# Layer-1 expert routing compared in 16-bit tables, half slots in two column groups, result rows in two banks

### What is the reference?

```python
gout = x @ Wgate + bgate
topv, topi = jax.lax.top_k(gout, K)                  # K = 2 of E = 8
topw = jax.nn.softmax(topv, axis=-1)
combine = jnp.sum(jax.nn.one_hot(topi, E, dtype=x.dtype) * topw[..., None], axis=-2)
x1 = jnp.einsum('bsh,ehf->bsef', x, W1) + b1         # H = 128, F = 256
x2 = jnp.einsum('bsh,ehf->bsef', x, W2) + b2
z = x1 * x2
g = jnp.einsum('bsef,efg->bseg', z, Wg) + bg
o = g * jax.nn.sigmoid(g) * (jnp.einsum('bsef,efg->bseg', z, Wl) + bl)
y = jnp.einsum('bsef,efh->bseh', o, W3) + b3
return jnp.einsum('bse,bseh->bsh', combine, y)
```

### What does the change do?

Constant tables `rows_of_lo` (0 to 127, each 32 times) and `rows_of_hi` (0 to 35) are written by GpSimd during layer 0. The comparisons read and write 16-bit values; `is_lo` is made by two instructions, with the choices innermost, and the choice's number is multiplied into `held` instead. The arithmetic after the inverse is shorter. The prefix sum stands earlier in TensorE's program. Two expert weight sets instead of three are loaded before the first gathered rows are waited for. The matmuls of half slots use two groups of 64 weight columns instead of four of 32. From tile 19 on, result rows alternate between banks 5 and 7.

```diff
-        slot, lo, hi = sb("slot", [P, 2, T]), sb("lo", [P, 2, T]), sb("hi", [P, 2, T])
+        slot, lo, hi = sb("slot", [P, 2, T]), sb("lo", [P, 2, T], BF16), sb("hi", [P, 2, T], BF16)
+        rows_of_lo, rows_of_hi = sb("rows_of_lo", [P, P, 2 * T], BF16), sb("rows_of_hi", [P, J1, 2 * T], BF16)
...
-        is_lo = sb("is_lo", [P, 2 * T, P], BF16)
-        held = sb("held", [P, 2 * T, 2, J1], BF16)
+        is_lo = sb("is_lo", [P, P, 2 * T], BF16)
+        held, in_column = sb("held", [P, 2, J1, 2 * T], BF16), sb("in_column", [P, J1, 2 * T], BF16)
...
+        def y_bank(k):
+
+            return bank[7 if k % 2 and k >= 19 else 5]
...
-                if n == 3:
+                if n == 2:
                     for g in range(3):
                         sp.wait_ge(s_xg[g], 16)
...
+                if n == FFN0_AFTER:
+                    pool.wait_ge(s_cb, 16)
+                    pool.tensor_copy(rows_of_lo[:], cbf("iota", P).unsqueeze(2).broadcast_to([P, P, 2 * T])).then_inc(s_tables, 1)
+                    pool.tensor_copy(rows_of_hi[:], cbf("iota", J1).unsqueeze(2).broadcast_to([P, J1, 2 * T])).then_inc(s_tables, 1)
...
-            act.activation(held[:, :, 1, :], held[:, :, 0, :], ACT.Copy, scale=c("part", 1)).then_inc(s_ids, 1)
+            act.activation(held[:, 1], in_column[:], ACT.Copy, scale=c("part", 1)).then_inc(s_ids, 1)
...
                 for i in range(2 * T):
-                    pe.wait_ge(s_islo, i + 1)
-                    mm = pe.matmul(inverse_bank[:, 0:2 * J1], is_lo[:, i, :], held[:, i, :, :], start=(i == 0), stop=(i == 2 * T - 1))
+                    if i % T == 0:
+                        pe.wait_ge(s_islo, i // T + 1)
+                    mm = pe.matmul(inverse_bank[:, 0:2 * J1], is_lo[:, :, i], held[:, :, :, i], start=(i == 0), stop=(i == 2 * T - 1))
...
             queries(0)
+            prefix(1)
             keys_values(5)
             sum_kv(4)
             keys_values(6)
-            prefix(1)
             sum_kv(5)
...
-                groups_ = [(0, P)] if width == P else [(32 * g, 32 * g + 32) for g in range(4)]
+                groups_ = [(0, P)] if width == P else [(0, HALF), (HALF, P)]
...
                     if k >= 3:
-                        pe.wait_ge(t_ysb, k - 2)
+                        pe.wait_ge(t_ysb, k - (3 if k >= 19 else 2))
                     for at, width, j in UNITS[k - 2][1]:
                         for a in range(2):
-                            mm = pe.matmul(bank[5][0:width, 2 * at:2 * at + P], oT2[:, (k - 2) % 2, a, at:at + width], weights(expert_of(j), P * a, P),
+                            mm = pe.matmul(y_bank(k)[0:width, 2 * at:2 * at + P], oT2[:, (k - 2) % 2, a, at:at + width], weights(expert_of(j), P * a, P),
...
-                shape = [P, n, width]
+                shape = [P, width, n]
                 hi_n = hi[:].rearrange("p k t -> p (k t)")
-                tt(held[:, :, 0, :], c("iota_j", width).unsqueeze(1).broadcast_to(shape), hi_n[:, 0:n].unsqueeze(2).broadcast_to(shape), ALU.is_equal)
+                dve.wait_ge(s_tables, 2)
+                tt(in_column[:], rows_of_hi[:], hi_n.unsqueeze(1).broadcast_to(shape), ALU.is_equal)
                 dve.sem_inc(s_dveset, 1)
+                own.mark(dve.tensor_tensor(held[:, 0], in_column[:], cbf("row", n).unsqueeze(1).broadcast_to(shape), ALU.mult))
...
-                for i in range(2 * T):
-                    dve.tensor_scalar(is_lo[:, i, :], cbf("iota", P), lo_n[:, i:i + 1], float(i + 1), ALU.is_equal, ALU.mult).then_inc(s_islo, 1)
+                for k in range(2):
+                    rows = slice(T * k, T * k + T)
+                    dve.tensor_tensor(is_lo[:, :, rows], rows_of_lo[:, :, rows], lo_n[:, rows].unsqueeze(1).broadcast_to([P, P, T]), ALU.is_equal).then_inc(s_islo, 1)
...
                 dve.wait_ge(s_inv, 1)
-                ts(once[:], bank[4][:, 0:J1], 1.0, ALU.max)
-                own(dve.reciprocal(share[:], once[:]))
-                stt(share[:], bank[4][:, J1:2 * J1], 1.0 / P, share[:], ALU.add, ALU.mult)
-                stt(from1[:], share[:], float(2 * T), once[:], ALU.mult, ALU.add)
+                own(dve.tensor_copy(number[:], bank[4][:, 0:J1]))
+                stt(from1[:], bank[4][:, J1:2 * J1], float(2 * T), number[:], ALU.mult, ALU.add)
                 dve.sem_inc(s_route, 1)
-                ts(rocc[:], bank[4][:, 0:J1], 1.0, ALU.is_ge)
+                stt(ra[:], bank[4][:, J1:2 * J1], float(2 * T), number[:], ALU.mult, ALU.add)
+                ts(rocc[:], number[:], 1.0, ALU.is_ge)
...
+                if k == J1:
+                    rows_ready(k)
                 if 1 <= k <= J1:
...
-                if 2 <= k <= J1 + 1:
-                    dve.wait_ge(t_y, k - 1)
...
+                if 2 <= k <= J1 + 1 and k != J1:
+                    rows_ready(k)
```

More of the change, by code:

```diff
@@ L102 @@
 at = 0
-for name, width in (("ident", 128), ("heads", 128), ("heads_hgd", 128), ("mine", 4), ("mine_u", 2), ("gk_head", 8), ("rep8", 8), ("rep4", 4), ("rep2", 2), ("later", 64), ("head", P // 8), ("iota_e", 8), ("iota_j", J1),
+for name, width in (("ident", 128), ("heads", 128), ("heads_hgd", 128), ("mine", 4), ("mine_u", 2), ("gk_head", 8), ("rep8", 8), ("rep4", 4), ("rep2", 2), ("later", 64), ("head", P // 8), ("iota_e", 8),
                     ("trash0", J0), ("trash1", J1), ("reset", 128), ("thresholds", 32), ("reset_two", 2 * E), ("row_high", 1), ("row_low", T), ("part", 1), ("unit_full", 1), ("unit_mini", 1)):
@@ L110 @@
 at = 0
-for name, width in (("before", 128), ("not_after", 128), ("ones", 128), ("iota", 128), ("spread", 128), ("local", 512), ("first", 512)):
+for name, width in (("before", 128), ("not_after", 128), ("ones", 128), ("iota", 128), ("spread", 128), ("local", 512), ("first", 512), ("row", 2 * T)):
     CB[name] = at
@@ L131, in constants @@
     f["iota_e"] = np.broadcast_to(np.arange(E), (P, E))
-    f["iota_j"] = np.broadcast_to(np.arange(J1), (P, J1))
     f["trash0"] = N + P * np.arange(J0)[None] + p[:, None]
@@ L146, in constants @@
     i = p[:, None] % WIN
+    b["row"] = np.broadcast_to(n + 1, (P, 2 * T))
     b["spread"] = p[:, None] % 64 == p[None] % WIN
@@ L249, in program @@
         te_f, te = sb("te_f", [P, 1]), sb("te", [P, 1], I32)
-        once, share = sb("once", [P, J1]), sb("share", [P, J1])
+        number = sb("number", [P, J1])
         neg_bq = sb("neg_bq", [P, 1])
@@ L367, in program @@
         s_brow, s_b3, s_bcol = sem("bias_rows_in"), sem("b3_in"), sem("bias_columns")
-        s_te, s_ends = sem("tile_experts"), sem("expert_ends")
+        s_te, s_ends, s_tables = sem("tile_experts"), sem("expert_ends"), sem("row_tables")
         s_yk = s_we + [s_rout1]
@@ L899, in _ @@
                 act.wait_ge(s_tsum, i + 1)
-                act.copy(x[:, 4 * i + 2:4 * i + 4, :], bank[(4, 7, 0, 2)[i]][:, 0:2 * P].rearrange("p (t d) -> p t d", d=P)).then_inc(s_resP, 1)
+                act.copy(x[:, 4 * i + 2:4 * i + 4, :], bank[(4, 3, 0, 2)[i]][:, 0:2 * P].rearrange("p (t d) -> p t d", d=P)).then_inc(s_resP, 1)
         @block.tensor
@@ L1388, in sums_of @@
             def sums_of(i):
-                return bank[(4, 7, 0, 2)[i]]
+                return bank[(4, 3, 0, 2)[i]]
             pe.wait_ge(s_bo, NPAIR)
@@ L1519, in slot_factors @@
                 own.wait()
-                shape = [P, n, width]
+                shape = [P, width, n]
                 hi_n = hi[:].rearrange("p k t -> p (k t)")
-                tt(held[:, :, 0, :], c("iota_j", width).unsqueeze(1).broadcast_to(shape), hi_n[:, 0:n].unsqueeze(2).broadcast_to(shape), ALU.is_equal)
+                dve.wait_ge(s_tables, 2)
+                tt(in_column[:], rows_of_hi[:], hi_n.unsqueeze(1).broadcast_to(shape), ALU.is_equal)
                 dve.sem_inc(s_dveset, 1)
+                own.mark(dve.tensor_tensor(held[:, 0], in_column[:], cbf("row", n).unsqueeze(1).broadcast_to(shape), ALU.mult))
             def tokens_at_slots():
                 lo_n = lo[:].rearrange("p k t -> p (k t)")
-                for i in range(2 * T):
-                    dve.tensor_scalar(is_lo[:, i, :], cbf("iota", P), lo_n[:, i:i + 1], float(i + 1), ALU.is_equal, ALU.mult).then_inc(s_islo, 1)
+                for k in range(2):
+                    rows = slice(T * k, T * k + T)
+                    dve.tensor_tensor(is_lo[:, :, rows], rows_of_lo[:, :, rows], lo_n[:, rows].unsqueeze(1).broadcast_to([P, P, T]), ALU.is_equal).then_inc(s_islo, 1)
             def sources():
                 dve.wait_ge(s_inv, 1)
-                ts(once[:], bank[4][:, 0:J1], 1.0, ALU.max)
-                own(dve.reciprocal(share[:], once[:]))
-                stt(share[:], bank[4][:, J1:2 * J1], 1.0 / P, share[:], ALU.add, ALU.mult)
-                stt(from1[:], share[:], float(2 * T), once[:], ALU.mult, ALU.add)
+                own(dve.tensor_copy(number[:], bank[4][:, 0:J1]))
+                stt(from1[:], bank[4][:, J1:2 * J1], float(2 * T), number[:], ALU.mult, ALU.add)
```

(13 more changed lines are left out.)

### What does the profiler show before the change?

The page is one execution under the profiler, slowest core; times in us unless marked ns, Lnnn a source line. Parts: engine busy times, 40 slices in busy tenths (PEclk is TensorE's granted clock), DMA queues, the critical chain, the costliest instruction groups (busy, mean ns, idle before and its releaser), DMA issues.

```text
span 365.7 us, 12609 instructions
## 1 busy us (share of the span) xinstructions
PE 326.2 (89%) x4584; PEld 276.8 (76%) x4587; DVE 228.7 (63%) x713; ACT 173.3 (47%) x500; POOL 161.0 (44%) x223
## 2 busy tenths in 40 slices
PE   0877899999999899989976879997999999999985
PEld 0456677778999787667653469997999899999854
DVE  4758678785111689989989847765774444444414
ACT  1536266476646665756576523433334444434301
POOL 9130666010000678703206262553546888874230
PEclk9999899999999999999999689999999999999999
DMA  7990112300771111010030879886988899982038
GB/s 226 347 324 20 38 47 69 88 2 2 196 202 45 30 47 31 16 59 33 32 117 0 272 231 373 237 272 169 300 240 260 259 321 289 269 267 103 24 84 281
DMA packets 36477, 56.87 MB, mean 155 GB/s; under 512 B 4224, under 2 KB 15808, under 8 KB 36416
## 3 DMA queue, kind: packets, MB, share of 16 engines
q1 hardware_dynamic: 31840, 46.15, 40.0%
q0 software_dynamic: 4000, 8.86, 7.7%
q10 hardware_dynamic: 576, 1.05, 0.9%
HBM read 46.37 MB, written 9.67 MB: 153 GB/s over the span
## 4 chain that ended last, share of the span: by engine, by line
PE 66%; DVE 15%; issue 6%; DMA 5%; ACT 4%; POOL 2%; SPq 1%; DVEq 1%; ACTq 0%; POOLq 0%
PE bank L1334 25%; PE bank L1381 4%; PE bank L1061 4%; PE bank L1141 4%; PE bank L1127 4%; PE bank L1034 3%; DVE rmax L1599 2%; PE bank L1084 2%; DMA xn<-y_rows 2%; DMA cb<-in_cb 2%; DVE shared L1603 2%; PE bank L1049 2%; PE bank L1310 1%; DVE rden L1815 1%; PE bank L981 1%
## 5 line engine op out<-in xcount | busy, mean ns | idle before, releaser
L1334 PE MATMUL bank<-kf,shared 128*128 128x128 f32 (+1 forms) x960 | 70.1, 250 | 1.1 <-issue 1.1
L1334 PEld LDWEIGHTS bank<-kf,shared 128*128 128x128 f32 (+1 forms) x960 | 67.1, 154 | 2.3 <-issue 1.5
L575 POOL DMA_INDIRECT y_rows<-rows,to x36 | 36.7, 1020 | 43.3 <-DVE rows L1869 41.3
L886 ACT ACTIVATE we<-bank,bcol 128x128 f32<-128x128 f32 (+1 forms) x78 | 23.4, 354 | 52.1 <-PE bank L1334 51.4
L1861 DVE SCALAR_TENSOR_TENSOR we<-bank,bcol,we 128x128 f32<-128x128 f32 (+1 forms) x78 | 22.5, 333 | 38.7 <-ACT we L886 38.7
L568 POOL DMA_INDIRECT rows<-xn_rows,from x36 | 34.9, 970 | 20.3 <-issue 10.4
L1334 PE MATMUL bank<-xtT,shared 128*128 128x128 f32 (+1 forms) x480 | 39.3, 254 | 0.7 <-issue 0.5
L1599 DVE TENSOR_REDUCE rmax<-bank 128x8 f32<-128x512 f32 (+2 forms) x48 | 30.1, 628 | 13.5 <-PE bank L1034 10.8
L487 POOL TENSOR_TENSOR shared<-gkgv,cf 64x128 f32<-64x128 f32 x8 | 3.2, 398 | 79.5 <-ACT gkgv L685 79.5
L869 ACT ACTIVATE kexp<-bank,bcol 128x128 f32<-128x128 f32 (+1 forms) x78 | 23.5, 355 | 30.6 <-PE bank L1334 30.5
L1334 PEld LDWEIGHTS bank<-xtT,shared 128*128 128x128 f32 (+1 forms) x480 | 35.5, 156 | 2.7 <-issue 2.2
(11 more groups left out here) (273 smaller groups left out, 666.4 us busy)
## 6 DMA issues: line engine op xcount, KB each, us to landing
shared<-in_w1s SPq DMA_DIRECT2D x39, 512.0 KB, 4.9
shared<-in_w1s SPq DMA_DIRECT2D x39, 256.0 KB, 4.6
we<-in_we SPq DMA_DIRECT2D x8, 514.0 KB, 3.6
xn_rows<-xn SPq DMA_DIRECT2D x8, 256.0 KB, 2.6
x<-in_x SPq DMA_DIRECT2D x4, 256.0 KB, 3.6
xs_rows<-kf POOLq DMA_DIRECT2D x4, 256.0 KB, 7.5
y_rows<-kf POOLq DMA_DIRECT2D x4, 256.0 KB, 10.4
w1s<-in_w1s SPq DMA_DIRECT2D x2, 512.0 KB, 16.1
```

The lines of the kernel that those rows point to most:

```text
L575: pool.indirect_dma_start(out=y1_rows, in_=ysb[0:rows, i % 4, :], in_offset=None, out_offset=bass.IndirectOffsetOnAxis(ap=to1[0:rows, col: ...
L886: last = act.activation(sil2[:, (k - 1) % 2, a, at:at + width], bank[(1, 3)[(k - 1) % 2]][:, P * a + at:P * a + at + width], ACT.Silu, bia ...
L1334: mm = pe.matmul(to[lo_:hi_], weights_[:, lo_:hi_], columns, start=start, stop=stop)
```

### What were the times without the change?

| what | value |
|---|---|
| time, median of 3 runs | 367.77 us (365.31 to 368.25) |
| the profiled execution: its time, its span | 367.51 us, 365.7 us |
| TensorE (PE) busy, matmuls | 326.2 us, 89% of the span, 4584 |
| TensorE weight loads (PEld) | 276.8 us, 76%, 4587 |
| VectorE (DVE) busy | 228.7 us, 63% |
| ScalarE (ACT) busy | 173.3 us, 47% |
| GpSimd (POOL) busy | 161.0 us, 44% |
| chain that ended last | PE 66%, DVE 15%, issue 6%, DMA 5%, ACT 4% |
| L1334 on that chain (first products of the layer-1 experts) | 25% of the span |
| granted TensorE clock, mean | 0.981 |

### Did it help?

The edit cost 1.1% of the run time.

The changed kernel takes 371.24 us (median of 20 runs, 368.73 to 372.64); the kernel before takes 367.38 us over its 20 runs (364.27 to 371.77). The ratio is 1.0108, 95% interval 1.008 to 1.0135: 1.1% slower. The profiled execution took 371.79 us, its span is 369.6 us, 3.9 us more than the span of before.

What follows compares the result with a forecast made beforehand. The prediction took TensorE as what waits or works in all three places of one core's chain. Routing 0.3, half slots 1.4 and result rows 0.9 sum to 2.6 us gained: 365.2 us, range 361.8 to 368.3.

Steps and rivals of the forecast that it cites:

- The step that failed: Layer 0: GpSimd's table copies lie in a long idle stretch and cost nothing.
- The routing: Layer-1 routing: faster inverse and shorter arithmetic, less a charge for the moved prefix sum; net 0.3 us gained.
- The moved prefix sum: Layer-1 routing: placed earlier it starts no sooner, and GpSimd's last addition comes later; 1 us charged.
- TensorE's own pace: Layer-1 inverse matmuls: with faster comparisons TensorE itself becomes the limit, some 3.6 us; about 0.7 us gained.
- The shorter arithmetic: Layer-1 routing, after the inverse: without the 0.38 us reciprocal and one more step, about 0.6 us gained.
- Half slots: Four expert tiles: half as many narrow matmuls at about the same total, groups overlapping; 1.4 us gained.
- The rival: Half-slot tiles: 64-column groups don't overlap, products take nearly twice 2.05 us, end about 372 us; slower by over 1%: 0.11.
- The issue gap: Inside one half-slot tile: a 1.05 us gap in issue, counted as gained within the 1.4 us.
- The 0.4 us over the tiles: Half-slot expert tiles: 0.4 us gained with half as many matmul instructions, part of the 1.4 us.
- Result rows: Last result rows: a second bank removes about 0.9 us of the matmul's 1.04 us wait for VectorE.

### Why was the prediction wrong?

The prediction was 365.2 us and a gain of 2.6 us, with 0.11 for a loss of over 1%; measured were 371.24 us against 367.38 us, ratio 1.0108.

**The step that failed** is the sentence that GpSimd's table copies lie in a long idle stretch and cost nothing. GpSimd is idle there, but VectorE isn't, and the two don't work independently. The main cause of the slowdown is that the two copies, which GpSimd runs during the layer-0 attention, hold one VectorE multiplication for 5.20 us instead of 0.43; TensorE runs dry behind it, is granted 0.50 of its clock (1.2 of 2.4 GHz) for nearly 7 us, and that stretch, up to the first product of the layer-0 experts, is 6.49 us longer. Shown three ways: with the copies alone added to the kernel before, it took 374.07 us against 366.51; with the copies moved to a later stretch, the changed kernel took 365.79 us; with the tables written at the same place by an instruction that reads nothing from SBUF, it took 365.47 us. The Trainium skill, SBUF — State Buffer, section Who interferes with whom, says that a VectorE instruction with two SBUF inputs contends with a GpSimd instruction that reads SBUF, and not with one that only writes it. The runs agree: 5.20 us beside the copies, 0.42 us in the middle of the iota.

The profile of before could have told. VectorE's squares of 8 elements take 0.17 us there, and 0.69 us where GpSimd's addition runs beside them. The timeline of the kernel before:

```profile
180.16 0.17 DVE L1412 TENSOR_TENSOR sq<-rstd 128x8 f32<-128x8 f32 x1
...
180.71 0.72 POOL L598 TENSOR_TENSOR kf<-kf,kexp 128x256 f32<-128x256 f32 x1 [1.50 <-ACT kexp L751]
180.77 0.69 DVE L1412 TENSOR_TENSOR sq<-rstd 128x8 f32<-128x8 f32 x1
```

An instruction that is longer than its twins with the same shape, and ends when another engine's does, was in these traces a wait that no semaphore shows.

**The routing.** Forecast was 0.3 us gained up to the first expert tile; it became 1.5 us lost: 3.70 us more from the prefix sum to the first inverse matmul, 2.17 us less from there to the first product of the layer-1 experts. Three terms:

- The moved prefix sum was seen in its kind and charged too low, 1 us. With it alone put back the kernel took 368.62 us, 2.6 us less. It started no sooner, and GpSimd's list of experts, queued behind the delayed key addition, came 2 us later, and the last key sum with it. One step of that list also took 2.30 us beside VectorE's comparisons; with the prefix sum put back it took 0.41 us.
- The 0.7 us from TensorE's own pace did not come. VectorE's two row comparisons together take 2.35 us, at the low end of the 2.3 to 4.6 that were forecast, but the 32 inverse matmuls with every operand ready still take 4.56 us, 0.14 us each; the estimate was 3.6 in all, and no run shows it. In the kernel before, VectorE set the pace: the seven matmuls whose comparisons lay ready started within 0.2 us, at a granted clock of 1.00, and the others 0.16 us apart, one behind each comparison. In the changed kernel, whose inverse runs at a clock of 0.50, they start 0.14 us apart, and so they do at a clock of 1.00 in the first 1.4 us of the inverse in the kernel with both losses taken away; so the clock is not what holds them. What is new is the layout, in which neighbouring elements of either operand lie 32 elements apart, not side by side. That the layout is the cause is argued: no run changed it alone.
- The shorter arithmetic behaved as forecast (0.6 us): from the inverse's end to the first gather 0.80 us instead of 1.45. That gather lands in 2.69 us instead of 4.28, with two weight sets loading ahead of it instead of three, which no run changed alone.

**Half slots.** That the groups overlap was right: 64 matmuls of 64 columns take 2.08 us where 128 of 32 took 2.05. The rival, groups that don't overlap and an end at about 372 us, did not happen; that the measured time is near that figure is chance. The gain, forecast as 1.4 us, was sized too low. The issue gap was no accident: in the first tile of half slots it stands at the same place, after the 115th of the 128 matmuls, in the kernel before (1.05 us) and in the one with only the copies added (1.88 us), and is gone with 64. The 0.4 us over the tiles came as more, and behind the products, which did not get shorter: in the three tiles with such a burst of narrow products the next tile's first product starts 0.55 us after the product of the result rows begins, where it was 0.84, 0.97 and 0.92 us, 1.08 us in all. From the first product of result rows to the last but one the kernel before takes 124.00 us and the changed one 121.49, 2.51 us less; from the first product of the layer-1 experts to the end it is 3.41 us less in all.

**Result rows.** 0.9 us was forecast. From the last product but one to the end it is 18.21 us before and 18.22 after. The second bank did take away the wait for the row addition, but the change also puts the row addition of that tile ahead of VectorE's multiplication, on which the last product depends; the wait of 1.04 us became one of 0.98 us. The product before it waits 0.26 us instead of 0.62.

With both losses taken away, the tables written by the iota and the prefix sum at its old place, the kernel took 362.17 us, ratio 0.9874 to before (0.9804 to 0.9944): the rest of the change, taken together, is a gain.

### What carries over to other kernels?

An idle engine is a place for work only if it shares nothing with a busy one: before work goes to GpSimd, look at what VectorE runs in those microseconds, and make constants by an instruction that reads nothing (here that took the loss away, though one plain VectorE copy beside the iota still took 0.80 us for 0.23). Moving work earlier in an engine's program gains nothing if it still waits for the same releaser; everything that it overtakes is then late. To find a loss, line up the two timelines at the same events; here it lay 120 us ahead of the code that the change was about.

### What did the runs show of the hardware?

- The held VectorE multiplication did not get in between GpSimd's instructions. It started at 76.02 us, while a small GpSimd multiplication ran, and ended at 81.22 us, after both copies that followed (3.59 and 1.13 us); in the kernel with only the copies added it was the same, 5.21 us. In the kernel before, where no copy follows, the same multiplication also started among the small GpSimd multiplications and took 0.43 us, while those four took 0.94 us against 0.73 in the changed kernel: there GpSimd was the one that waited. Why VectorE lost its turn where the copies follow is not shown.
- The hold works in the other direction too. GpSimd's step on one element per partition took 2.30 us, against 0.40 before, beside VectorE's two 16-bit comparisons, and ended 0.2 us after them.
- VectorE's comparison of 1,152 elements took 0.76 us with 16-bit operands and 1.36 us in the kernel before, with 32-bit inputs. The Trainium skill, VectorE: DVE Perf Modes, section Mode 2×_1P — pack two bf16 into one 32-bit read, has two results per cycle for a two-input instruction on packed 16-bit operands, where one is the rule; the trace agrees roughly, at a ratio of 1.8.
